# VectorE normalises the last routed rows, and ScalarE's root for block 14 moves behind the last block's first layer

**Profiler page.** One profiled execution on the slowest core, in us unless ns is written; L12 is line 12 of the kernel. 1 busy time (PEld: TensorE's weight loads), 2 busy tenths in 40 slices (PEclk: granted clock), 3 DMA queues, 4 the chain that ended last, 5 costly groups with the idle time before them and its releaser, 6 DMA issues.

```text
span 709.5 us, 18732 instructions
## 1 busy us (share of the span) xinstructions
PE 620.1 (87%) x6430; PEld 358.4 (51%) x6430; DVE 560.8 (79%) x1722; ACT 482.7 (68%) x1110; POOL 445.7 (63%) x813
## 2 busy tenths in 40 slices
PE   3478799999999999999999999999998279999992
PEld 2344554555554554455545544544443147677772
DVE  7566699999999999899999998989962106776775
ACT  2226568888888888888888888887887244444530
POOL 5513234668787787787877877666666603445455
PEclk9657899999999999999999999999999579999997
DMA  5785989868658747676477466664311023333411
GB/s 114 157 208 150 230 213 228 224 167 159 163 121 200 177 106 207 163 147 161 123 164 183 100 161 173 120 159 92 67 36 26 30 61 87 102 106 97 122 56 37
DMA packets 143959, 95.70 MB, mean 135 GB/s; under 512 B 11884, under 2 KB 139717, under 8 KB 143864
## 3 DMA queue, kind: packets, MB, share of 16 engines
q1 hardware_dynamic: 138728, 85.82, 51.3%
q0 software_dynamic: 4096, 7.81, 3.6%
q10 hardware_dynamic: 1040, 0.87, 0.5%
HBM read 47.70 MB, written 45.74 MB: 132 GB/s over the span
## 4 chain that ended last, share of the span: by engine, by line
PE 68%; ACT 12%; DMA 6%; DVE 5%; issue 5%; SPq 2%; POOL 2%; another core or an unknown queue 0%; ACTq 0%; POOLq 0%; DVEq 0%
PE ps_b L586 15%; PE ps_o L613 15%; ACT prob L850 8%; PE ps_a L1504 8%; PE ps_b L1498 4%; PE ps_a L568 4%; PE ps_f L527 3%; PE ps_m L631 2%; PE ps_a L1498 2%; PE ps_f L517 2%; PE ps_f L1498 2%; DVE mx L1056 2%; DMA out<-o 2%; PE ps_m L659 2%; DMA stack<-part 2%
## 5 line engine op out<-in xcount | busy, mean ns | idle before, releaser
L1056 DVE TENSOR_REDUCE mx<-ps_a 128x2 f32<-128x512 f32 (+1 forms) x576 | 358.7, 651 | 48.9 <-PE ps_a L568 47.0
L850 ACT ACTIVATE prob<-ps_b 128x512 f32<-128x512 f32 (+1 forms) x576 | 302.9, 586 | 66.0 <-PE ps_b L586 64.6
L586 PE MATMUL ps_b<-qs,ks 59*128 59x256 bf16 (+1 forms) x1152 | 187.7, 269 | 23.8 <-ACT prob L850 14.6
L568 PE MATMUL ps_a<-ks,qs 56*128 56x256 bf16 (+1 forms) x1152 | 186.0, 272 | 10.8 <-DMA ks<-stack 6.5
L613 PE MATMUL ps_o<-prob,vp 128*32 128x256 f32 (+1 forms) x2304 | 152.5, 376 | 0.0
L586 PEld LDWEIGHTS ps_b<-qs,ks 59*128 59x128 bf16 x1152 | 76.7, 95 | 118.5 <-ACT prob L850 64.0
L1648 POOL DMA_INDIRECT out<-res,dest x64 | 62.3, 974 | 78.5 <-DVE res L1621 62.6
L1351 POOL DMA_INDIRECT routed<-row,slot x64 | 67.1, 1049 | 34.7 <-issue 31.3
L613 PEld LDWEIGHTS ps_o<-prob,vp 128*32 128x32 f32 x2304 | 57.8, 109 | 52.6 <-issue 32.0
L568 PEld LDWEIGHTS ps_a<-ks,qs 56*128 56x128 bf16 x1152 | 74.3, 96 | 19.4 <-DVE mx L1056 8.0
L1504 PE MATMUL ps_a<-w_sb,prob 128*128 128x128 f32 x512 | 59.7, 275 | 2.1 <-ACT prob L1556 2.1
(11 more groups left out here) (155 smaller groups left out, 1023.8 us busy)
## 6 DMA issues: line engine op xcount, KB each, us to landing
stack<-part SPq DMA_DIRECT2D x36, 384.0 KB, 3.6
qs<-stack SPq DMA_DIRECT2D x72, 192.0 KB
ks<-stack SPq DMA_DIRECT2D x72, 192.0 KB
stack<-part SPq DMA_DIRECT2D x36, 256.0 KB, 3.6
stack<-part SPq DMA_DIRECT2D x36, 128.0 KB, 4.5
routed<-empty SPq DMA_DIRECT2D x8, 520.0 KB, 5.0
rows_sb<-routed SPq DMA_DIRECT2D x16, 260.0 KB, 2.9
xt<-x SPq DMA_DIRECT2D x16, 256.0 KB, 2.9
```

The costliest lines, as they stand in the source:

```text
L568: ins = nc.tensor.matmul(ps_a[:, n % 3, qt * S:qt * S + keys.stop - keys.start], qs[half, b, hp, qt * P:(qt + 1) * P], ks[half, b, hp, key ...
L586: ins = nc.tensor.matmul(ps_b[:, 1 - e, kt * n:(kt + 1) * n], ks[half, u % STACKS, hp, kt * P:(kt + 1) * P], qs[half, u % STACKS, hp, quer ...
L850: nc.scalar.activation(prob[:, hp, half * n:(half + 1) * n], ps_b[:, half, 0:n], ACT.Exp).then_inc(exp_done, 1)
L1056: nc.vector.reduce_max(mx[:, u % 2, :, col], ps_a[:, n % 3].rearrange("p (t k) -> p t k", t=2)[:, :, 0:k], axis=AX).then_inc(max_done, 1)
```

**Timings so far.**

| | before |
|---|---|
| time, median of three | 693.2 us |
| span of the profiled execution | 709.5 us |
| busy PE / DVE / ACT / POOL | 620.1 / 560.8 / 482.7 / 445.7 us |
| 560.00 to 571.30 us: busy PE, DVE, ACT, POOL | 0.25, 1.35, 1.89, 5.18 us |
| 693.50 to 700.00 us: busy PE, DVE, ACT, POOL | 3.84, 4.77, 0.20, 4.44 us |
| 700.00 to 709.50 us: busy PE, DVE, ACT, POOL | 0.00, 2.77, 0.20, 4.61 us |
| chain of waits: PE, ACT, DVE, POOL | 68%, 12%, 5%, 2% |

**Reference program.**

```python
x = layernorm(x + attention(x))                  # mean, variance, rows normalised
tokens = x.reshape(-1, 128)                      # 8192 tokens
gates = softmax(tokens @ Wg); idx = argmax(gates)
loc = cumsum(one_hot(idx)) - 1                   # place in the expert's queue
mask = one_hot(idx) * (loc < 1024)
hidden = relu(expert_in @ W1 + b1)               # 128 -> 512
expert_out = hidden @ W2 + b2                    # 512 -> 128
x = layernorm(x + gate * expert_out)
```

**Patch.** VectorE normalises the two halves of the last unit's rows, as soon as GpSimd has the root; GpSimd leaves them out for that unit alone. In block 15 ScalarE takes block 14's root after the fourth relu instead of before it.

```diff
+        def norm_last_rows():
+            u, g = U - 1, batch(U - 1)
+            dve.wait_ge(rstd_ready, g + 1)
+            dve.wait_ge(scattered[g % 3], 32 * (g // 3))
+            for t in range(2):
+                last = nc.vector.tensor_scalar(row[:, g % 3, t, 0:D], y[:, u % 2, t], mv[:, t, 0:1], rstd[:, 0, t:t + 1],
+                                               ALU.subtract, ALU.mult)
+            last.then_inc(x1_ready, 1)
...
             if at == (3, 0):
+                if u - 2 == U - 1:
+                    norm_last_rows()
                 if there(u - 1):
...
                 deviation(u - 2)
-                norm_rows(u - 2)
+                if u - 2 < U - 1:
+                    norm_rows(u - 2)
...
                     take_root(k - 2, hk, 0, CT)
-                if k == LASTK and f == FT - 1:
-                    take_root(k - 1, 1 - hk, 0, CT)
                 act.wait_ge(hidden, FT * k + f + 1)
                 nc.scalar.activation(hT[:, hk, f], ps_h[f], ACT.Relu, bias=b1_sb[:, he, f:f + 1]).then_inc(hT_ready, 1)
+            if k == LASTK:
+                take_root(k - 1, 1 - hk, 0, CT)
```

**Forecast.** It took GpSimd to bound the drain, and VectorE's wait for matmuls, then GpSimd's scatters, to limit the tail. Terms of -1.5 and -1.7 us summed to -3.2; it predicted 690.2 us, 8 times in 10 between 688.9 and 691.9.

**After the run.** Run time stayed within half a per cent, down by 0.27%.

The kernel after takes 690.91 us (median of 20 runs, 688.96 to 692.70) against 692.69 us (20 runs, 689.92 to 695.45). The ratio is 0.9973, with a 95% interval of 0.9961 to 0.9985: faster by 0.27%, 1.9 us of 692.7, between 1.0 and 2.7 us. That lies in the stated range of 688.9 to 691.9, but the gain is about 60% of the 3.2 us of the sum and stays just inside 0.3%, where the likeliest case was over 0.3%.

What follows compares the result with a forecast made beforehand.

Steps and rivals of the forecast that it cites:

- the stated range: Whole kernel: the time lies between 688.9 and 691.9 us, 8 times in 10.
- the 3.2 us of the sum: Whole kernel: -1.5 us in the drain of the routing and -1.7 us in the last block's tail.
- the likeliest case: Whole kernel: faster by over 0.3%, chance 0.70; within 0.3% had 0.26, slower 0.04.
- GpSimd stays the bound: Drain ahead of the experts: counts stay ready before GpSimd takes them, so its places and scatters move up: -1.5 us.
- the tail's term: Last block: fourth relu and second layer start about 1.4 us sooner; -1.4 to -2.0 us, say -1.7.
- the row of GpSimd's scatters: Kernel's end: if VectorE's half comes up to 2.7 us sooner, scatters in a row leave about 2.0 us.
- the better clock: Last block: TensorE keeps its clock better over the shorter gap, so VectorE's second half could come up to 2.7 us sooner.
- its worst case: Experts' start and last second layer: clock eats the drain's gain, and a worse clock costs 2 us net: about 694 us.
- the first part: Drain of the routing: VectorE's normalisation of the last unit's rows brings -1.5 us.
- TensorE's clock: Experts' start: clock, low after the idle stretch, rises no sooner and eats the drain's gain; alone, about 691.5 us.
- The worse clock in the last second layer: Last block: a worse clock there costs some 2 us more than the earlier start gives.

**Why the forecast had the direction right and the gain too large.**

**The main cause of the measured gain is the drain.** The whole change made the kernel faster by 0.27% (0.15 to 0.39%), 1.9 us. GpSimd spent 1.59 us on normalising the last unit's rows, in one chain with the places and scatters on which the experts wait. VectorE does it in 0.60 us beside that chain. From the last unit's residual add to TensorE's first work on routed rows the four traces with VectorE's rows have 17.12 to 17.37 us, the four with GpSimd's rows 18.59 to 18.92: means of 17.22 and 18.81, 1.6 us less. The forecast said that GpSimd stays the bound there and that 1.5 us come of it, and so it was: it turned to the last unit's places in the experts' queues 1.60 us sooner, and the counts that they need were ready 0.58 us ahead of it. By time alone, VectorE's rows without the root's move gave a ratio of 0.9981 (0.9956 to 1.0006), which fits 1.5 us but can't be told from nothing; the trace carries this.

The Trainium skill's page "SBUF — State Buffer", section "Who interferes with whom", says that a tensor_scalar on VectorE can, under conditions on its operands, take a port pair that it shares with GpSimd, and that the other engine then stands fully blocked. This trace shows no such cost: GpSimd's two products beside VectorE's rows took 0.19 us each, against 0.19 and 0.20 us in the kernel before, where VectorE did no such work.

**The step that failed is the tail's term**: the forecast had the fourth relu of the last block (15) stand ahead of block 14's root on ScalarE, so that the second layer starts sooner, and gave this another 1.4 to 2.0 us, say 1.7. With the root's move alone the kernel took 693.51 us against 693.20, a ratio of 1.0017 (0.9993 to 1.0040): a gain of over 0.5 us is excluded. Three things were wrong or left out in that term.

1. It took a wait of VectorE in one profiled execution for the rule. There VectorE stood 1.85 us, until 701.74 us, waiting for the matmuls of the second half of block 15. In the other traces with the root in its old place it did not wait ahead of this half. The time from the second layer of block 13 to the last scatter was 26.31 us in that execution, but 24.28, 24.88 and 24.28 in the other three with the old place, against 24.29 to 24.32 in the three with the new place and all scatters.
2. It did name the row of GpSimd's scatters as a limit, but only as one that cuts 2.7 us to 2.0. It is in fact what the old order already reached. In all seven traces with every scatter the first of the last eight starts 15.35 to 15.36 us after block 13's second layer, when block 14's rows are ready; block 14's root, taken 12.15 to 12.16 us after it, comes no sooner in the new order. Seven steps of 1.28 us from there make the 24.3 us. With block 14's four scatters left out, GpSimd waits for VectorE and the end moves up 0.50 us more. While that row holds the end, a second layer that starts 1.36 us sooner is worth nothing.
3. With the old root order and TensorE kept busy in its pause, the tail was 24.28 us although the second layer started as late as before. In these traces the old order loses time only where TensorE ran slowly behind the pause, and not always then. Of the four traces with the old place, two show the granted clock falling to half there (1.2 GHz, at a pause of 2.14 us), and those had tails of 24.28 and 24.88 us; the one whose pause was filled kept the full clock. The profiled execution of the kernel before, the fourth, shows a granted clock of 1.00 up to 699 us, so no row shows the better clock from which the forecast took its 2.7 us; yet the second layer's last result came 8.1 us after its start, against 3.85 in the kernel after. What slowed it in that one execution stays open.

**That the time lies in the stated range is no sign for the tail's term.** The range, 688.9 to 691.9 us, begins 1.3 us under the 693.2 us from which it was reckoned, so the drain alone reaches it; and those 693.2 us, a median of three runs, lie 0.5 us above the median of twenty. The forecast's sum, 693.2 - 3.2, gives 690.0 and not the 690.2 that it states, and its worst case, read as written (the first part lost and 2 us net lost at the end), gives 695.2 and not about 694; neither bears on the outcome.

**The way by which the forecast saw the gain being lost, TensorE's clock, is at most a small part.** The forecast feared that the clock, low after the idle stretch, rises no sooner though the experts start sooner. In the profiled executions of before and after it looked so: the first stretch of the experts, from TensorE's first work on routed rows to the first second layer, took 11.31 us before and 12.47 after. Over three traces each without extra matmuls it is 11.31, 11.88 and 12.17 against 12.11, 12.42 and 12.47, 0.5 us more on average, with a spread of 0.9 us among those of the kernel's old drain. With ten matmuls of no use put ahead of the experts in either kernel the clock was full in time, and the stretch took 9.09 us in both; the change was then worth 2.35 us between the medians, and 2.2 us by the traces. So the clock may take back some 0.5 us of the drain's gain, which three traces a side do not settle, and by the traces the whole sum of 3.2 us did not come back without it; by time alone it could have, as either median has an interval of some 3.6 us. The worse clock in the last second layer, which the forecast feared too, did not come: it was 1.00 in all four traces with the new root order. The Trainium skill's page "TensorE: Matmul & The Clock Gate", Part 1, says that the throttled state is the default and that activity releases it; the traces agree: 0.50 while TensorE waits for the rows and still in the first of the added matmuls, 0.99 to 1.00 in the later ones.

Together, by the traces: 1.6 us in the drain, less up to 0.5 at the start, and 0 to 0.6 in the tail give 1.1 to 2.2 us; 1.9 was measured.

**What to carry to other kernels.**

Work taken off the engine whose instructions follow one another without a gap up to a barrier moves the barrier by about as much (here 1.59 us of GpSimd's, and 1.6 us at the experts' first work), if what else the barrier needs keeps ahead of it. At the end of a kernel, look first for the queue that runs gapless to the last instruction (here eight scatters, 1.28 us from start to start): an earlier input to an engine ahead of it is worth nothing until that queue has gaps. A wait seen in one execution is not a term of a sum; ask whether it would be there in the next one, above all where the matmuls behind it ran slower than elsewhere in the same trace.

**Unexpected in the hardware.**

- A pause of TensorE of 2.14 us, after a long stretch at full clock, was followed by a fall of the granted clock to half shortly after work had begun again (0.70 and 0.50 in the windows behind it, in the trace with VectorE's rows alone), in two of the three traces with this pause. With pauses of 0.78 or 0.43 us it stayed at 1.00 through the last second layer in all five.
- In the profiled execution before, matmuls that were recorded as started by 697.1 us, at a granted clock of 1.00, released their reader only at 701.64 us. The records of starts and of the clock alone would not have shown it. This execution was the odd one in its attention part too, where the last residual add came 15 to 19 us later than in the other seven traces.
- Ten matmuls that compute nothing useful, put into TensorE's idle time ahead of the experts, shorten the experts' start by 2.2 to 3.4 us in the traces; in time this gave a ratio of 0.9975 (0.9949 to 1.0001) on the kernel before, which can't quite be told from nothing.
